# Earlier fills and loads for an attention stage, and value stores in smaller pieces

### What does this kernel compute?

```python
def _split_heads(x):
    B, L, _ = x.shape
    return x.reshape(B, L, N_HEADS, HEAD_DIM).transpose(0, 2, 1, 3)

q, k, v = (_split_heads(t) for t in (x @ Wq + bq, ctx @ Wk + bk, ctx @ Wv + bv))
scores = jnp.einsum('bhqd,bhkd->bhqk', q, k) * scale
probs = softmax(scores)          # sparsemax(scores) in the first one
out = jnp.einsum('bhqk,bhkd->bqhd', probs, v).reshape(B, T, d)
```

### What does the change do?

The fills of all three buffers are issued by GpSimd in the projection stage, right behind its clearing of the value tile. The loads of queries and keys of the first two groups are issued by SyncE in the middle of the units, behind the waits for the stores of the first quarter. Values are stored in pieces of two 128-token tiles: eight stores with 1024 keys and four with 512 in place of four each. The attention stage starts with the loads of the third group's queries and keys and of two groups of values.

```diff
--- before.py
+++ after.py
@@ -654,9 +654,10 @@
         self.v_loaded = [s.sem(f"v_loaded{j}") for j in range(2)]
         self.v_stored = s.sem("v_stored")
 
-    def fill(self, pool, buf):
-        pool.memset(self.qa[64:128, buf, :, :].bitcast(F32), 0.0).then_inc(self.filled, 1)
-        pool.memset(self.ka[64:128, buf, :, :].bitcast(F32), 1.0).then_inc(self.filled, 1)
+    def fill(self, pool):
+        for buf in range(self.BUFS):
+            pool.memset(self.qa[64:128, buf, :, :].bitcast(F32), 0.0).then_inc(self.filled, 1)
+            pool.memset(self.ka[64:128, buf, :, :].bitcast(F32), 1.0).then_inc(self.filled, 1)
 
     def load_qk(self, sp, n):
         buf = n % self.BUFS
@@ -675,10 +676,9 @@
 
     def finish_first(self, sp):
 
-        self.load_qk(sp, 1)
-        self.load_v(sp, 0)
         self.load_qk(sp, 2)
-        self.load_v(sp, 1)
+        for n in range(2):
+            self.load_v(sp, n)
 
 
 def project_heads(nc, name, ps, x_t, kv_t, nk, w, bias, bv_dram, loaded, q_parts, k_parts, v_groups, tiles):
@@ -721,18 +721,19 @@
                 sp.dma_start(dest(what, 0, m, b, j), hi[:, u % 3, :].bitcast(F32)).then_inc(hi_stored[u % 3], 16)
                 sp.wait_ge(lo_ready, u + 1)
                 sp.dma_start(dest(what, 1, m, b, j), lo[:, u % 3, :].bitcast(F32)).then_inc(lo_stored[u % 3], 16)
-            for i in range(3):
-                sp.wait_ge(hi_stored[i], 16 * len(range(i, U // 4, 3)))
-                sp.wait_ge(lo_stored[i], 16 * len(range(i, U // 4, 3)))
-            tiles.load_qk(sp, 0)
-            part = nk // P // 2
+                if u == U // 2 - 1:
+                    for i in range(3):
+                        sp.wait_ge(hi_stored[i], 16 * len(range(i, U // 4, 3)))
+                        sp.wait_ge(lo_stored[i], 16 * len(range(i, U // 4, 3)))
+                    for n in range(2):
+                        tiles.load_qk(sp, n)
             for b in range(B):
-                for c in range(0, 2 * part, part):
-                    sp.wait_ge(v_ready, b * TV // B + c + part)
-                    sp.dma_start(v_groups[4 * b:4 * b + 4, :, c * P:(c + part) * P].rearrange("g p n -> p g n"),
-                                 v_all[:, 4 * b:4 * b + 4, c:c + part, :, :].rearrange("p g c h n -> p g (c h n)")
+                for c in range(0, nk // P, 2):
+                    sp.wait_ge(v_ready, b * TV // B + c + 2)
+                    sp.dma_start(v_groups[4 * b:4 * b + 4, :, c * P:(c + 2) * P].rearrange("g p n -> p g n"),
+                                 v_all[:, 4 * b:4 * b + 4, c:c + 2, :, :].rearrange("p g c h n -> p g (c h n)")
                                  ).then_inc(tiles.v_stored, 16)
-            sp.wait_ge(tiles.v_stored, 64)
+            sp.wait_ge(tiles.v_stored, 16 * B * (nk // P) // 2)
             for j in range(3):
                 sp.wait_ge(hi_stored[j], 16 * len(range(j, U, 3)))
                 sp.wait_ge(lo_stored[j], 16 * len(range(j, U, 3)))
@@ -795,9 +796,8 @@
             pool.wait_ge(v_cleared, 1)
             pool.memset(v_all[:, :, :, :, 16:17].rearrange("p g c h o -> p (g c) (h o)"), 1.0).then_inc(v_cleared, 1)
             pool.wait_ge(v_cleared, 2)
-            pool.wait_ge(lo_ready, U)
-            tiles.fill(pool, 0)
-            pool.wait_ge(tiles.filled, 2)
+            tiles.fill(pool)
+            pool.wait_ge(tiles.filled, 2 * tiles.BUFS)
 
 
 def dense_attention(nc, name, ps, ident, slot_pick, spread, nk, tiles, o_all):
@@ -866,8 +866,6 @@
 
         @block.gpsimd
         def _(pool):
-            tiles.fill(pool, 1)
-            tiles.fill(pool, 2)
             pool.memset(rden_parts[64:128, :].bitcast(F32), 0.0).then_inc(zeroed, 1)
             for n in range(G - BUFS):
                 pool.wait_ge(pv_done, NC_ * (n + 1))
```

### Where does the old version spend its time?

How to read it: one execution, slowest core, us unless ns; L and a number is a source line. 1 busy time by engine, 2 the same in 40 slices (tenths; PEclk the granted TensorE clock), 3 DMA queues, 4 the chain that set the end, 5 groups by cost and what they waited for, 6 DMA issues and landing times. The chain is left out here.

```text
span 3674.1 us, 39781 instructions
## 1 busy us (share of the span) xinstructions
PE 2806.2 (76%) x12862; PEld 1807.2 (49%) x12862; DVE 2203.0 (60%) x4947; ACT 1432.8 (39%) x2218; POOL 326.4 (9%) x145
## 2 busy tenths in 40 slices
PE   2999998345566666666999967787787697799588
PEld 2444444232233333336888854554543576454377
DVE  4666674766777677624555444556564555676377
ACT  1444442213777777732222212212143232166221
POOL 0000000001000000001112101011110111200021
PEclk7999999676777777777999988998888798799699
DMA  1000000024011110001011010000241110632010
GB/s 55 13 13 13 13 9 13 23 72 139 1 24 24 24 29 24 1 8 69 34 51 51 26 37 12 1 0 0 73 104 25 44 40 14 188 70 53 19 48 29
DMA packets 49516, 136.62 MB, mean 37 GB/s; under 512 B 8664, under 2 KB 20960, under 8 KB 44768
## 3 DMA queue, kind: packets, MB, share of 16 engines
q1 hardware_dynamic: 49376, 135.01, 12.4%
HBM read 106.28 MB, written 28.31 MB: 37 GB/s over the span
## 5 line engine op out<-in xcount | busy, mean ns | idle before, releaser
L1679 PE MATMUL ps<-m1e_x_part_s,m1e_up_part_s 128*128 128x512 f32 x1296 | 298.0, 391 | 22.0 <-POOL m1e_up_part_s L1775 15.9
L1449 ACT ACTIVATE l1a_over_s<-l1a_sc_s,l1a_minus_step_s 128x1024 bf16<-128x1024 f32 x256 | 290.0, 1138 | 3.0 <-DVE l1a_minus_step_s L1323 1.7
L1679 PEld LDWEIGHTS ps<-m1e_x_part_s,m1e_up_part_s 128*128 128x128 f32 x1296 | 243.8, 189 | 74.1 <-issue 23.7
L1263 DVE MAX8 l1a_cand_s<-ps 128x8 f32<-128x128 f32 x1024 | 213.3, 284 | 72.0 <-PE ps L1158 68.8
L1191 PE MATMUL ps<-l1a_probs_s,l1h_v_s 128*32 128x256 f32 x1024 | 126.4, 583 | 157.9 <-ACT l1a_probs_s L1457 156.3
L1722 ACT ACTIVATE m1e_act_out_s<-ps 128x512 f32<-128x512 f32 x108 | 64.7, 599 | 346.8 <-PE ps L1679 346.8
L1435 ACT ACTIVATE l1a_sc_s<-ps,l1a_minus_tau_s 128x1024 f32<-128x1024 f32 x128 | 142.0, 1112 | 142.2 <-DVE l1a_minus_tau_s L1292 53.4
L976 DVE TENSOR_REDUCE l3a_shift_s<-ps 128x1 f32<-128x1024 f32 x128 | 150.4, 1220 | 51.9 <-PE ps L893 51.9
L538 DVE TENSOR_SCALAR l0a_probs_s<-l0a_probs_s 128x1024 f32<-128x1024 f32 x128 | 88.5, 691 | 150.5 <-ACT l0a_probs_s L605 150.0
L1158 PE MATMUL ps<-l1h_ka_s,l1h_qa_s 128*128 128x512 f32 x256 | 132.8, 564 | 55.4 <-DVE l1a_cand_s L1263 45.2
L605 ACT ACTIVATE l0a_probs_s<-ps 128x1024 f32<-128x1024 f32 x128 | 131.0, 1024 | 104.6 <-PE ps L455 103.4
(11 more groups left out here) (530 smaller groups left out, 5837.7 us busy)
## 6 DMA issues: line engine op xcount, KB each, us to landing
m1ew_up_s<-m_up SPq DMA_DIRECT2D x9, 1536.0 KB, 6.2
l1h_ka_s<-l_k_parts SPq DMA_DIRECT2D x16, 512.0 KB, 7.9
l3h_ka_s<-l_k_parts SPq DMA_DIRECT2D x16, 512.0 KB, 8.2
m1ew_down_s<-m_down SPq DMA_DIRECT2D x9, 768.0 KB, 4.1
l0a_w_s<-l_w SPq DMA_DIRECT2D x16, 384.0 KB, 2.9
m3ew_up_s<-m_up SPq DMA_DIRECT2D x6, 768.0 KB, 4.2
l1h_qa_s<-l_q_parts SPq DMA_DIRECT2D x16, 256.0 KB, 6.0
l_v_groups<-l1p_v_all_s SPq DMA_DIRECT2D x4, 1024.0 KB, 9.7
```

Of the source, the lines that this page charges most:

```text
L1263: ins = nc.vector.max(cand[:, r, 8 * (c + j * 4):8 * (c + j * 4) + 8], ps[:, A0 + f % 2, c * P:(c + 1) * P])
L1449: nc.scalar.activation(over[:, done % 2, :], sc[:, r, :], ACT.Relu, bias=minus_step[:, r:r + 1], accum_out=total[:, i, r:r + 1]).then_inc( ...
L1679: ins = nc.tensor.matmul(ps[:, 2 * (u % 2) + way, :], up_parts[a][:, k, way, c, :], x_parts[b][:, k, half * BANK:(half + 1) * BANK], start ...
```

### What were the times without the change?

| | |
|---|---|
| median of 3 runs | 3668.53 us (3667.42 to 3675.92) |
| the profiled execution | 3675.92 us, span 3674.1 us, granted TensorE clock 0.854 |
| TensorE busy | 2806.2 us (76%) |
| VectorE busy | 2203.0 us (60%) |
| ScalarE busy | 1432.8 us (39%) |
| GpSimd busy | 326.4 us (9%) |
| projection stages in the trace, first product to first product of attention | 808.27 to 854.27; 2639.36 to 2669.22; up to 3185.55 |

### What did the forecast say?

It took the path at the joints to run through VectorE's casts, queued unit stores and the last value store. About +14 us per long joint, twice, and +3 in the middle make +31, discounted to +26: 3694 us, range 3671 to 3716.

### Faster or slower?

The kernel now needs 1.4% more time.

The changed kernel takes 3721.14 us (median of 4 runs, 3720.1 to 3727.87), the one before 3667.98 us beside it: ratio 1.0145, 95% interval 1.0126 to 1.0165, 53 us slower. The profiled execution after has a span of 3725.1 us against 3674.1 us. Nearly all of the 51 us lies in the three projection stages.

| stage | before, us | after, us | difference |
|---|---|---|---|
| first projection (1024 keys) | 46.0 | 66.6 | +20.6 |
| second projection (512 keys) | 29.9 | 42.4 | +12.5 |
| third projection (1024 keys) | 46.5 | 66.9 | +20.4 |
| second attention, to the load of its output weights | 155.7 | 152.9 | -2.8 |

What follows compares the result with a forecast made beforehand.

Steps and rivals of the forecast that it cites:

- the casts beside the fills would be held until each memset ends: Projection units: GpSimd's memsets hold VectorE's casts, one cast slipping in per memset; some 7 us later per long stage.
- unit stores issued behind the loads would wait: Middle of the units: 3 MB of loads occupy the queue, stores stand behind, VectorE takes up values late; 8 to 12 us.
- 3 us off each joint for the smaller last store: Handover from projection to attention: halved value stores start earlier and the last is smaller; 2 to 4 us off, summed as 3.
- the middle stage +3 us: Second projection stage, with half the keys: the same effects together cost about +3 us.
- nothing at the start of attention waits for what was moved: Start of attention: no wait is for the second group's queries and keys or the fills; moving them takes nothing off the path.
- 5 us off because the two delays might overlap: Whole kernel: held casts and stores waiting behind loads may overlap, so the sum of +31 us was lowered to +26.

### Why the kernel got slower, and where the prediction was right and wrong

The main cause: the stage that makes queries, keys and values was bound by its transfers, and the change both gave it more to transfer and let the transfer engines idle. Before, the 16 transfer engines were busy 94% of the 38 us from the first store to the end of the first such stage. Busy time is 35.7 us before and 44.4 us after (+8.7), idle time 2.3 us before and 14.0 us after (+11.7); together 20.4 of the 20.6 us by which the stage grew.

- The busy part is the second group's load of queries and keys, 1.5 MB that had run at the start of attention, where the first and third attention did not wait for it: they take the same with and without the early load. At the 214 GB/s at which such loads ran with all engines busy, 1.57 million bytes take 7.3 us. With only the first group loaded in the middle of the units, busy time was 36.8 us again, the long stages were 7.2 and 8.3 us shorter than after the whole change, and a cast's wait for its store's buffer was 8.4 us in place of 16.0 us.
- The idle part is mostly VectorE's casts held by GpSimd's memsets: with the loads put back and the fills left early, the engines were idle 11.6 us of the stage. Units were cast late, so stored late.
- The rest, about 2.4 us (14.0 less 11.6), goes with the wait for a buffer, which kept the values back until the load traffic was through. TensorE, idle for 21.17 us, then began them at a granted clock of 0.50, and its last 48 value products took 13.23 us where the pace of before gives 10.5 us. With six buffers in place of three that wait was gone, and TensorE idled 17.5 us at the end of the stage instead of 4; the stage shortened by 3.5 us only.

Taken one at a time, the parts nearly add up. Small value stores alone changed the three stages by +0.1 us in sum. With the early fills added they took 22.5 us more than before; with the early loads added instead, 26.1 us more, less 2.5 us in the second attention. The sum, 46 us, leaves 5 us of the 51, and 4 of them are in the second stage: there one cast lost to three memsets in a row and lasted 6.63 us, where with the loads put back no cast of that stage lasted over 1.76 us.

```profile
2668.21 6.63 DVE L779 CAST m2p_hi_s<-m2p_full_s 128x512 fp32r<-128x512 f32 x1
```

What decides which of the two happens was not tried.

The prediction, point by point:

- It said that the casts beside the fills would be held until each memset ends, as one 128x2 operation had been held for 6.90 us before, and that one cast would slip in per memset. Right: casts lasted up to 3.09 us beside memsets. The size, 7 us per long stage (six units in 16 us in place of 9), was 2 to 3 us too small: the six units took 17.8 us in place of 7.6, and the stages grew by 9.9 and 8.9 us between the kernel with small stores alone and the one with the early fills added. In the Trainium skill, page "SBUF — State Buffer", section "Who interferes with whom", the pair of ports shared by the two engines is an exclusive lock held for a whole instruction, and a cast is among the operations that can take it. By that rule the trace agrees: a cast either ran or stood, and GpSimd's memset that met it reads 3.78 us in place of 3.51.
- It said that unit stores issued behind the loads would wait, that the cast of the fourth unit after them would wait for its buffer and that this would keep the values back, at 8 to 12 us per long stage. The wait was there, 16.04 us long, and the early loads alone made the long stages 10.8 and 10.0 us longer than small stores alone. The size was right, the reason only in part: with buffers enough that no cast waited, only 3.5 and 3.6 us per long stage came back. It is the transfer engines' time that counts, and the price is mostly that of the added bytes. With the loads issued by ScalarE, in a queue of their own, SyncE's stores took up to 15.6 us to land as well. The Trainium skill, page "DMA: Bandwidth & Descriptors", section "Issuing engines are not separate DMA queues", has transfers of all issuing engines share the same 16 engines; the trace agrees.
- It took 3 us off each joint for the smaller last store. This step failed: small stores alone changed the three stages by +0.1 us in sum. The 9 to 10 us at the joint were read as the latency of the last 1 MB store; they were the end of a backlog, with the engines at 406 GB/s and fully busy until about 1 us before the joint. The sum had no term for how busy the transfer engines already were (0.94).
- It gave the middle stage +3 us. This term was mis-sized: the stage grew by 12.5 us, 5.0 us by the loads, 3.5 us by the fills, and 4 us that go with the long held cast.
- It said that nothing at the start of attention waits for what was moved. Right: in the second attention both traces have five waits of 2.0 to 2.6 us for keys, the first some 35 us after the start, and neither has one for the second group's. The 2.8 us that this attention took less lie behind the last of these waits, where TensorE's granted clock was 0.75 over the last 21 us before and 0.88 over the last 18 us after; they are no gain of the earlier loads that a run shows.
- It took 5 us off because the two delays might overlap. This step failed too: in the first stage fills alone cost 9.9 us and loads alone 10.8 us, and both together 20.6 us. One adds idle time and the other mostly busy time to the same bound resource.

Together: 26 us forecast, 53 us measured, just above the range. Of the gap of 27 us, 2 x 3 us are the smaller stores at the long joints, 5 us the discount, some 7 us the middle stage (12.5 less the 3 forecast and less 2.8 in its attention), and some 6 us the sizes of the two delays in the long stages, nearly all of it the held casts. The other 3 us lie between traces and medians (51 against 53 us) and in the long stages, without a cause shown.

### What carries over to other kernels?

Before work is moved into a stage, read that stage's own transfer share, not that of the whole span: here the span's mean was 37 GB/s and the stage's 318 GB/s, at 94% busy. Idle time at a joint that ends with the last store may be the tail of a backlog; then splitting the last store doesn't shorten it (+0.1 us over three stages here), while fewer bytes shorten the stage (7 to 8 us here with one group's load taken out of it). A memset on an idle GpSimd is not free while VectorE runs casts whose results are stored by transfer engines that have no time to spare: 9 to 10 us per long stage here.

### What did the runs show of the hardware that was not expected?

- A load into 32 partitions with long rows costs the transfer engines about twice as much per byte as a value store from 128 partitions: 214 against 406 GB/s, at a full share in both. The Trainium skill, page "SBUF — State Buffer", section "Door 1: The DMA port swizzle", gives 189 GB/s measured for 32 partitions against 328 GB/s for 128, as half of the ports are reached; the traces agree with the factor of about two, though the number of partitions wasn't varied here.
- Back-to-back memsets on GpSimd usually let one held cast in between (casts of 1.4 to 3.1 us), but in two of the five traces with early fills one cast, in the second stage, stood through three memsets of 1.80 us, for 6.63 us.
- Once the transfer engines had no backlog, a value store of 512 KB landed in 2.9 us (median), with one issued for every two value tiles of about 0.86 us; with a backlog the same store took 7.8 to 10.7 us.
